# Global-attention loop: centring and its square moved ahead of the sums of squares and the exponentials

### What is the reference?

```python
x = x + _L1_attn_ref(_layernorm(x, axis=-1), L1_attn_W_q, L1_attn_W_k, L1_attn_W_v)

def _L1_attn_ref(x, W_q, W_k, W_v):
    Q = _l2norm(jnp.einsum('bnd,ed->bne', x, W_q))
    K = _l2norm(jnp.einsum('bnd,ed->bne', x, W_k))
    V = jnp.einsum('bnd,ed->bne', x, W_v)
    C = x.shape[1]
    global_feat = jnp.sum(K * V, axis=1, keepdims=True) / C
    return Q * global_feat
```

### What was edited?

TensorE's loop forms the centring of sequence b + 2 before the two sums of squares instead of after them. ScalarE's loop squares it after the copy of v and before the logarithms and exponentials of the sums, instead of after them. Nothing else differs, and the work is the same.

```diff
                     mm3(pe, m.ps[:, Q + k, :], (wh[:, k, :], wl[:, k, :]), (xh[:], xl[:])).then_inc(projected, 1)
+                ln.centre(pe, b + 2)
                 for i in (1, 0):
                     pe.wait_ge(squared, START + 2 * b + 2 - i)
                     pe.wait_ge(ss_logged, START + 2 * b)
                     pe.matmul(m.ps[:, SS + i, :], ones[:], squares[:, i, :], start=True, stop=True).then_inc(ss_done, 1)
-                ln.centre(pe, b + 2)
...
                 act.activation(v[:], m.ps[:, V, :], ACT.Copy).then_inc(v_kept, 1)
+                ln.square(act, b + 2)
                 for i in (1, 0):
                     act.wait_ge(ss_done, START + 2 * b + 2 - i)
...
                     act.activation(rn[:, i, :], rn[:, i, :], ACT.Exp, scale=-0.5,
                                    bias=m.unscale[:, 1:2]).then_inc(rn_done, 1)
-                ln.square(act, b + 2)
```

### What did one profiled run look like?

The page is one execution under the profiler, slowest core; times in us unless marked ns, Lnnn a source line. Parts: engine busy times, 40 slices in busy tenths (PEclk is TensorE's granted clock), DMA queues, the critical chain, the costliest instruction groups (busy, mean ns, idle before and its releaser), DMA issues. The chain is left out here.

```text
span 2228.6 us, 52799 instructions
## 1 busy us (share of the span) xinstructions
PE 1890.4 (85%) x16968; PEld 1435.6 (64%) x16969; DVE 1606.6 (72%) x2910; ACT 1409.6 (63%) x3986; POOL 1300.1 (58%) x1115
## 2 busy tenths in 40 slices
PE   4269976716998589999999999776899999999996
PEld 4158862415887267777777777432677777777774
DVE  4548886654888478787888888353788878788872
ACT  5125554122555468888788887465688788878873
POOL 4354430146444388787887887101887877778771
PEclk9979989657999799999999999898999999999998
DMA  6212241022223311101101101000111111110101
GB/s 203 79 56 57 53 109 39 10 70 76 60 55 92 117 27 26 26 22 24 28 20 28 24 21 28 4 0 3 32 23 24 24 25 26 25 28 19 26 23 39
DMA packets 97178, 93.02 MB, mean 42 GB/s; under 512 B 15493, under 2 KB 75708, under 8 KB 96888
## 3 DMA queue, kind: packets, MB, share of 16 engines
q1 hardware_dynamic: 86648, 72.89, 12.9%
q0 software_dynamic: 9216, 17.86, 2.3%
q10 hardware_dynamic: 1152, 0.25, 0.1%
HBM read 39.14 MB, written 24.53 MB: 29 GB/s over the span
## 5 line engine op out<-in xcount | busy, mean ns | idle before, releaser
L2029 POOL TENSOR_TENSOR mac_probs<-mac_probs,mac_prec 128x512 f32<-128x512 f32 x256 | 265.0, 1041 | 205.4 <-DVE mac_prec L1844 204.9
L1705 ACT ACTIVATE mac_probs<-banks,mac_nmax 128x128 f32<-128x128 f32 x1024 | 358.6, 385 | 0.2
L1801 DVE TENSOR_TENSOR route_pool<-banks,tables 128x1024 f32<-128x1024 f32 x256 | 300.9, 1216 | 35.6 <-ACT route_pool L1665 30.9
L2009 POOL TENSOR_TENSOR route_pool<-route_pool 128x1024 f32<-128x1024 f32 x128 | 303.1, 2368 | 39.8 <-DVE route_pool L1801 16.5
L849 POOL DMA_INDIRECT y_tokens<-moe_bench,moe_goal x160 | 156.5, 978 | 205.0 <-DVE moe_bench L793 149.5
L1835 DVE TENSOR_REDUCE mac_nmax<-banks 128x4 f32<-128x512 f32 x256 | 164.9, 686 | 139.8 <-PE banks L1533 139.8
L2020 POOL TENSOR_TENSOR mac_qkn<-route_pool,mac_rc 128x1024 f32<-128x1024 f32 x128 | 243.7, 1904 | 15.4 <-issue 7.0
L841 POOL DMA_INDIRECT x_sorted<-route_pool,route_index x128 | 124.0, 969 | 214.0 <-DVE route_index L665 121.5
L1705 ACT ACTIVATION_READ_ACCUMULATOR mac_probs<-banks,mac_nmax 128x1 f32 x1024 | 231.4, 226 | 0.0
L389 PE MATMUL banks<-w,moe_gh 128*128 x640 | 179.5, 357 | 48.2 <-DVE moe_gl L783 30.6
L56 PE MATMUL banks<-wqkv_h,mac_hh 128*128 128x512 f32 x384 | 179.2, 467 | 27.1 <-POOL mac_hl L1984 21.6
(11 more groups left out here) (308 smaller groups left out, 5181.4 us busy)
## 6 DMA issues: line engine op xcount, KB each, us to landing
mac_v_even<-mac_v SPq DMA_DIRECT2D x224, 128.0 KB, 2.2
moe_xs<-x_sorted SPq DMA_DIRECT2D x192, 72.0 KB
route_pool<-y_tokens SPq DMA_DIRECT2D x16, 512.0 KB, 6.8
y_tokens<-moe_bench,moe_goal POOLq DMA_INDIRECT x160, 2.2
x_sorted<-blank SPq DMA_DIRECT2D x34, 72.0 KB, 1.6
moe_bench<-in_L_attn_x SPq DMA_DIRECT2D x8, 256.0 KB, 5.3
route_pool<-in_L_ffn_W SPq DMA_DIRECT2D x4, 512.0 KB, 6.4
x_sorted<-route_pool,route_index POOLq DMA_INDIRECT x128
```

Source lines behind the costliest of these rows:

```text
L1705: e = act.activation(probs[:, r, p, :], m.ps[:, S + r, p * P:(p + 1) * P], ACT.Exp, bias=nmax[:, r, p:p + 1], accum_out=psum[:, r, p:p + 1])
L1801: turn = dve.tensor_tensor(turned[:, i, :, :].rearrange("q k (h s j) -> q k h s j", s=2, j=DH // 2), q[:, :, :, ::-1, :] if i else q, tabl ...
L2009: pool.tensor_tensor(sums[:], turned[:, 0, :, :], turned[:, 1, :, :], ALU.add).then_inc(added, 1)
L2029: pool.tensor_tensor(probs[:, r, :, :], probs[:, r, :, :], prec[:, r, :].unsqueeze(2).to_broadcast([P, HP, P]), ALU.mult).then_inc(shared[ ...
```

### How fast was the old version?

| what | before |
|---|---|
| median of 3 runs | 2226.79 us (2222.18 to 2232.82) |
| time of the profiled execution | 2230.44 us |
| span of the profiled execution | 2228.6 us |
| sums of squares (L2153), start of the first and of the last matmul | 1459.7 and 1515.2 us |
| round to round (key logarithm, L2176, 1484.02 to 1491.77) | 7.75 us |
| 1480 to 1488 us: PE, DVE, ACT, POOL busy | 6.29, 4.73, 5.97, 0.61 us |
| granted TensorE clock, 1464 to 1518 us | 1.00 |

### What did the forecast say?

The prediction took the loop from key logarithm to next logarithm to bound each round: 7.56 + 0.91 = 8.47 us, about 0.7 us lost in each of eight rounds, 5.6 us in all, giving 2232.4 us, range 2226 to 2239.

### Faster or slower?

| what | before | after |
|---|---|---|
| median time (10 runs each) | 2227.98 us | 2243.72 us |
| time and span of the profiled execution | 2230.44, 2228.6 us | 2240.84, 2239.1 us |
| seven rounds, first to last key scaling (L2203) | 54.23 us (1462.25 to 1516.48) | 67.74 us (1459.25 to 1526.99) |
| a round | 7.75 us | six of 9.86 to 9.93 us, one of 8.39 us |
| granted TensorE clock in the rounds | 1.00 | 0.5 and 1.0 by turns |

A forecast was written before the change was run, and what follows sets the result against it.

The forecast's parts named there:

- ScalarE's 1.37 us wait for the variance: Global-attention rounds: ScalarE idles 1.37 us for TensorE's variance; the change was to take this out of ScalarE's loop.
- another loop: ScalarE's chain in a round, exponentials through variance, logarithm and key square to sum of squares; claimed no longer to bind.
- the loop of the keys: Key logarithm, VectorE work, projections, sum, next logarithm: 7.56 us, 0.19 us short of the round; centring adds about 0.91.
- 5.6 us was forecast: Loss over eight global-attention rounds at about 0.7 us each.
- the sum for that loop: Key logarithm to next logarithm: 4.22 + 2.18 + 1.16 = 7.56 us, plus 0.91 us of centring, 8.47 us.
- the strongest argument for another outcome: Centring hides in waits, rounds take 7.56 us, 1.5 us gained, 2225.3 us; faster by over 0.5% got chance 0.03.

### Why was the prediction wrong?

The main cause of the slowdown is TensorE's clock. The change leaves TensorE idle for 2.52 us in one piece ahead of the projections, the granted clock falls from 1.00 to 0.50 at their start or up to 1.3 us later in six of seven rounds, and the projections and the centring behind them take 4.58 to 4.65 us instead of 3.12. That costs six times about 1.5 us, 9 us of the 14.5. With two more matmuls in that idle stretch the clock stayed at 1.00, every round took 8.38 or 8.39 us, and the kernel took 2233.67 us instead of 2243.72. The forecast was 2232.4 us with a range of 2226 to 2239.

- What held: the centring ahead of the sums lengthens the loop that runs from the key logarithm over VectorE's work, the projections and the sum back to the next logarithm. ScalarE's 1.37 us wait for the variance, which the change removes, belongs to another loop; removing it did not shorten the round, because the loop of the keys was only just shorter than the round and grew. The forecast was a round of about 8.47 us, perhaps 0.1 us less; the round that kept its clock took 8.39 us, 0.64 us over the 7.75 before. With the centring cut to half its columns (and the clock kept up) the round fell to 7.96 us. This part of the loss is 7 x 0.64 = 4.5 us in the rounds and 0.9 us before the first key scaling, about 5.4 us where 5.6 us was forecast.
- What failed: the sum for that loop took the nine projection matmuls at 2.18 us and the centring at 0.91 us, prices at a clock of 1.00, and carried them over to rounds with another pattern of idle time. In six rounds of seven the projections measured 2.88 to 3.75 us, and with the centring 4.58 to 4.65 us where the two terms give 3.09. The range, to 2239 us, had no room for that, and the strongest argument for another outcome looked only for a gain.
- What could have been read from the page before: once the square is early, the variance follows the sums at once, and nothing is left for TensorE until VectorE has split the next operand. The weight load ahead of the variance already waited 2.53 us in each round, but the centring and the variance lay on either side of a stretch of 1.71 us without matmuls. The same trace showed the price at the lower clock: in the phase's first round the projections' starts lay 0.43 us apart, at a clock of 0.50, where later rounds have 0.23.

```profile
1456.77 0.63 PE L58 MATMUL banks<-glob_xl,glob_wh 128*128 128x512 f32 x1
1457.19 0.63 PE L56 MATMUL banks<-glob_xh,glob_wh 128*128 128x512 f32 x1
```

```profile
1448.00:1458.00 10.00, 6.98 (x11) 2.98 (x10) 2.20 (x4) 3.65 (x6) 0.61 (x1) 0.50 0.00 0
```

- Which half did it: with the centring alone moved ahead of the sums, and its square still late, TensorE stood idle 2.57 us, the clock fell too, and the kernel took 2237.86 us (ratio to before 1.0051, 1.0033 to 1.0069). So the centring had kept TensorE busy at the place where the clock needed it. That the early square is harmless by itself was not tried.
- That the projections were slowed by other engines' work beside them is ruled out: with the filling matmuls that work stayed where it was, and the projections ran at full speed.

The Trainium skill, page "TensorE: Matmul & The Clock Gate", section "HAM oscillation — how this bites in real kernels", describes a loop in which TensorE's waits, there for a DMA, make every tile begin at the lower clock, so that the change of clock is paid in each pass and not once. The trace here agrees that the price is paid again and again: six of the seven gaps of 2.52 us, here a wait for VectorE, were followed by a window of 2 us at 0.50 to 0.54, and the clock came back within the same round each time. It differs in that the fall came up to 1.3 us after the matmuls had begun, and that one gap in seven cost nothing.

### What carries over to other kernels?

Before moving a matmul off a place where TensorE would else be idle, add up the longest stretch without matmuls in the new order, and price what follows it at both clock levels, taking the lower price from any stretch of the trace that ran there. Work off the critical path can be what keeps the clock up: here 0.9 us of centring a round. When a stage slows by more than its chain explains, read the granted clock in windows shorter than a round, and test it by putting matmuls that nobody reads into the idle stretch.

### What was not expected of the hardware?

Idle stretches of 1.66 and 1.71 us left the clock at 1.00 in every round, and stretches of 2.52 and 2.57 us lost it in nearly every one, but not in all: in one round of the changed kernel the same 2.52 us passed and the clock stayed at 1.00, and so it did once over 2.57 us in the kernel with the centring alone moved. So in the changed kernel a round of the same work took 8.39 or 9.9 us. Why those rounds kept the clock isn't shown.
